# Two stacked attention layers on 8 cores: the first iteration written out, with the L1 folds between its stages

### What is the reference?

```python
def _cma(x1, x2, ...):                       # L0, twice: with ctx (a) and with fside (v)
    x1n, x2n = _ln(x1, ln1_g, ln1_b), _ln(x2, ln2_g, ln2_b)
    q, k, v = x1n @ Wq + bq, x2n @ Wk + bk, x2n @ Wv + bv
    attn = softmax(einsum('bqe,bke->bqk', q, k) * e ** -0.5)
    return einsum('bqk,bke->bqe', attn, v) @ Wo + bo
out = _cma(x, ctx, ...a) + _cma(x, fside, ...v) + x
y = _ln(out, ln_g, ln_b) @ fc_W + fc_b + out
# L1: no layer norm, keys are ctx
Q, K, V = y @ Wq + bq, ctx @ Wk + bk, ctx @ Wv + bv
return y + softmax(Q K^T * 512 ** -0.5) V @ Wo + bo
# x (32, 256, 512), ctx and fside (32, 256, 256), E = 512, all f32
```

### What was edited?

Each engine's program of iteration 0 is written out ahead of the loop, which now begins at iteration 1. The L1 folds stand between its stages in another order. Copies of u, copies of the bias rows and the weighing of the probabilities by the inverse sums go from VectorE to ScalarE. The column bk leaves the weight lines in memory (3,076 B to 3,072 B), comes with the vectors, and is put beside Wk on the chip by GpSimd. The load of batch item 0 goes ahead of the second half of qk of v. Some PSUM banks change their use.

```diff
-           for name, width in (("g1", 512), ("b1", 512), ("g2", 256), ("b2", 256), ("bq", 512), ("bv", 512))]
+           for name, width in (("g1", 512), ("b1", 512), ("g2", 256), ("b2", 256), ("bq", 512), ("bk", 512), ("bv", 512))]
...
-QK_WIDTH, VO_WIDTH = 512 + KEY_WIDTH, 256 + 512
+QK_WIDTH, QK_STRIDE, VO_WIDTH = 512 + 256, 512 + 256 + 8, 256 + 512
...
-        u_bank, small_bank, small_at = [A2, F2, F1], [A1, A1, F2], [0, 4, 0]
-        row_bank, fc_row_bank = {"v": F1, "1": N1}, F1
+        u_bank, small_bank, small_at = [A2, F2, F2], [A1, A1, A0], [0, 4, 0]
+        row_bank, fc_row_bank = {"v": N0, "1": F0}, F1
... sync
-            load_weights("qk", 1, "v", (0, 1))
+            load_weights("qk", 1, "v", (0,))
             load_batch(0)
+            load_weights("qk", 1, "v", (1,))
             load_weights("vo", 1, "v", (0, 1))
... tensor
             def fold_M(n, k):
+                pe.wait_ge(s["bk_ready"], n + 1)
...
-            for i, stages in ITERATIONS:
+            pe.wait_ge(s["xT0_split"], 1)
+            pe.wait_ge(s["xT1_split"], 1)
+            project(A0, "a", xT).then_inc(s["q_a_done"], 1)
+            turn_keys(0)
+            fold_u(0)
+            pe.wait_ge(s["m_copied"], 2)
+            project(A1, "v", xT).then_inc(s["q_v_done"], 1)
...
+            scores(A2, "a", kT["a"]).then_inc(s["s_a_done"], 1)
+            pe.wait_ge(s["O_split"], 2)
+            pe.wait_ge(s["row_step"], ROW_KEYS[1][-1])
+            fold_u(1)
+            fold_M_half(2, "1", 0)
...
+            scores(A0, "v", kT["v"]).then_inc(s["s_v_done"], 1)
+            fold_row("v")
+            fold_M_half(2, "1", 1)
+            pe.wait_ge(s["probs_a"], 1)
+            turn(A1, turned_probs("a")).then_inc(s["pT_a_done"], 1)
+            pe.wait_ge(s["probs_v"], 1)
+            turn(A2, turned_probs("v")).then_inc(s["pT_v_done"], 1)
+            pe.wait_ge(s["u_copied"], 2)
+            fold_O(2, "1", 0)
...
+            mix(A0, "a", rows_split["a"]).then_inc(s["c_a_done"], 1)
...
+            mix(A1, "v", rows_split["v"]).then_inc(s["c_v_done"], 1)
+            pe.wait_ge(s["M_split"], 3)
+            fold_O(2, "1", 1)
+            pe.wait_ge(s["c_a_split"], 1)
+            fold_m(2, "1")
+            pe.wait_ge(s["fc_row_step"], ND + 1)
+            pe.matmul(fc_row_bank[:, :], ones[:, :], u_part[:, :], start=True, stop=True).then_inc(s["row_done"], 1)
+            pe.wait_ge(s["c_v_split"], 1)
+            attention_out(A2, 0).then_inc(s["attn0_done"], 1)
+            attention_out(A1, 1).then_inc(s["attn1_done"], 1)
+            pe.wait_ge(s["row_copied"], 1)
+            turn_x(1)
+            pe.wait_ge(s["O_split"], 3)
+            fold_row("1")
+            turn_keys(1)
+            fold_u(2)
+
+            for i, stages in ITERATIONS[1:]:
... scalar
+            high_q("a", A0, 1)
+            high_k("a", N0, 1)
+            copy_u(0, "a")
+            high_k("v", N1, 1)
+            high_rows("a", a_hat, 1)
+            high_rows("v", v_hat, 1)
+            high_q("v", A1, 1)
+            copy_u(1, "v")
+            exponentials("a", A2, 1)
+            weigh("a", 1)
+            high_M(2, "1", (0, 1))
+            copy_row(bias_attn, row_bank["v"], 1)
+            exponentials("v", A0, 1)
+            weigh("v", 1)
+            high_M(2, "1", (2, 3))
+            high(flat(pT["a"], HI), A1[:, :], "pT_a", 1)
+            high(flat(pT["v"], HI), A2[:, :], "pT_v", 1)
+            scale_rows(2, "1", range(NE))
...
+            high_O(2, "1")
+            copy_row(bias_fc, fc_row_bank, 2)
+            high_x(1)
+            high_keys(1)
+            copy_row(bias_1, row_bank["1"], 3)
+            copy_u(2, "1")
... vector
+            dve.wait_ge(s["bk_ready"], 2)
             sum_raw_m(0, "a")
...
+            shift_queries(a, "a")
+            low_q("v", A1, 1)
+            softmax_bias("a", A2, 1)
             add_bias_row("v", "attn")
-            low_q("v", A1, a + 1)
-            take_moments_of_keys(n)
-            shift_queries(a, "a")
-            copy_u(1, "v")
-            copy_row(bias_attn, row_bank["v"], 1)
+            invert("a", 1)
+            shift_queries(a, "v")
+            split_M(2, "1", (0,))
+            softmax_bias("v", A0, 1)
+            invert("v", 1)
+            split_M(2, "1", (1,))
+            low(flat(pT["a"], LO), A1[:, :], flat(pT["a"], HI), "pT_a", 1)
+            low(flat(pT["v"], LO), A2[:, :], flat(pT["v"], HI), "pT_v", 1)
+            take_moments_of_keys(1)
+            low(flat(cT["a"], LO), A0[:, :], flat(cT["a"], HI), "c_a", 1)
+            low(flat(cT["v"], LO), A1[:, :], flat(cT["v"], HI), "c_v", 1)
+            take_moments_of_queries(1)
+            finish_moments(1)
... here as before: the row of fc, summed into u_part from raw_fc (fc_row_step)
+            split_O(2, "1")
+            copy_m(2, "1")
+            shift_queries(1, "a")
+            shift_queries(1, "v")
             add_bias_row("1", "1")
...
+            add_attention(0, 0, A2)
+            add_attention(0, 1, A1)
+            low_x(1)
+            dve.wait_ge(s["row_done"], 2)
             sum_rows(lambda e: WqT(2, e), lambda e: WkT(2, e, KEY_WIDTH)[:, C:KEY_WIDTH], "u_step", 2)
-            shift_queries(n, "v")
-            add_attention(a, 0, A2)
-            add_attention(a, 1, A1)
-            low_keys(n)
-            copy_m(2, "1")
-            copy_u(2, "1")
+            low_keys(1)
... gpsimd
+            def place_key_bias(n, k):
+
+                if n == 2:
+                    pool.wait_ge(s["G_done"], 1)
+                    pool.wait_ge(s["m_raw_step"], NE)
+                pool.tensor_copy(raw_qk[n % 2][:, :, QK_WIDTH:QK_WIDTH + 1],
+                                 column(k + "_bk").unsqueeze(2)).then_inc(s["bk_ready"], 1)
...
+            place_key_bias(0, "a")
+            place_key_bias(1, "v")
             spread_u(0, "a")
             normalise_batch(0)
             add_rows(0)
+            place_key_bias(2, "1")
+            add_rows(1, (0, 1))
             spread_u(1, "v")
-            add_rows(1)
+            add_rows(1, (2, 3))
+            fold_v_was_read(pool)
+            low_rows("a", a_hat, 1)
+            low_rows("v", v_hat, 1)
+            sum_raw_m(2, "1", (0, 1))
+            add_x_bias(0)
+            sum_raw_m(2, "1", (2, 3))
+            normalise_batch(1)
+            add_rows(2)
+            pool.wait_ge(s["fc_high"], 1)
...
```

More of the change, by code:

```diff
@@ L21 @@
 VECTORS = [(f"{k}_{name}", width) for k in ("a", "v")
-           for name, width in (("g1", 512), ("b1", 512), ("g2", 256), ("b2", 256), ("bq", 512), ("bv", 512))]
-VECTORS += [("1_bq", 512), ("1_bv", 512), ("ln_g", 512), ("ln_b", 512)]
+           for name, width in (("g1", 512), ("b1", 512), ("g2", 256), ("b2", 256), ("bq", 512), ("bk", 512), ("bv", 512))]
+VECTORS += [("1_bq", 512), ("1_bk", 512), ("1_bv", 512), ("ln_g", 512), ("ln_b", 512)]
 ROWS = (("attn", 0, 2), ("fc", 32, 1), ("1", 64, 1))
 KEY_WIDTH = 256 + 1
-QK_WIDTH, VO_WIDTH = 512 + KEY_WIDTH, 256 + 512
+QK_WIDTH, QK_STRIDE, VO_WIDTH = 512 + 256, 512 + 256 + 8, 256 + 512
 def build_kernel(nc, x, ctx, ctxT, fside, vectors, key_rows, rows, weights, fc_W, out):
@@ L98, in build_kernel @@
             for j in range(2):
-                raw_qk[j] = sb(f"raw_qk{j}", [P, NE, QK_WIDTH], on=folding)
+                raw_qk[j] = sb(f"raw_qk{j}", [P, NE, QK_STRIDE], on=folding)
                 raw_vo[j] = sb(f"raw_vo{j}", [P, NE, VO_WIDTH], on=folding)
@@ L114, in build_kernel @@
         rows_split, qT, pT, cT = ({"1": pair(n, "1")} for n in ("rows", "qT", "pT", "cT"))
-        sb("unused", [P, 544])
+        sb("unused", [P, 576])
         x_bias, o = (sb(n, [P, NT, D]) for n in ("x_bias", "o"))
@@ L148, in build_kernel @@
             columns_loaded key_row_loaded bias_rows_loaded fc_loaded ident_ready ones_ready
-            b2_spread b2_ready G_done H_done M_high M_split O_high O_split
+            b2_spread b2_ready bk_ready G_done H_done M_high M_split O_high O_split
             m_raw_step m_step m_done m_copied qk_first_ready qk_ready u_column_ready u_step u_done u_copied
@@ L270, in load_weights @@
             def load_weights(w, n, k, which):
-                target = {"qk": raw_qk, "vo": raw_vo}[w][n % 2]
+                target = (raw_qk[n % 2][:, :, 0:QK_WIDTH], raw_vo[n % 2][:, :, :])[w == "vo"]
                 for j, (first, end) in enumerate(pieces(w, k)):
@@ L441, in fold_M_half @@
                     mm = fold(G_of(n, j), lambda e: WqT(n, e)[:, j * P:(j + 1) * P], lambda e: WkT(n, e))
-                if half == 1:
-                    mm.then_inc(s["G_done"], 1)
+                mm.then_inc(s["G_done"], 1)
             def fold_O(n, k, j, chunks=range(NE)):
@@ L508, in _ @@
             fold_m(1, "v")
-            for i, stages in ITERATIONS:
+            pe.wait_ge(s["xT0_split"], 1)
[5 more added lines that the diff above has]
+            project(A1, "v", xT).then_inc(s["q_v_done"], 1)
+            pe.wait_ge(s["q_a_split"], 1)
```

(146 more changed lines are left out.)

33 lines of the change are left out of this document (removed).

### Where does the old version spend its time?

One profiled execution on the slowest core, in us unless ns is written; L12 is line 12 of the kernel. 1 busy time (PEld: TensorE's weight loads), 2 busy tenths in 40 slices (PEclk: granted clock), 3 DMA queues, 4 the chain that ended last, 5 costly groups with the idle time before them and its releaser, 6 DMA issues.

```text
span 228.4 us, 3423 instructions; the slowest of 8 cores (225.7 to 228.4 us)
## 1 busy us (share of the span) xinstructions
PE 208.3 (91%) x1188; PEld 170.7 (75%) x1188; DVE 162.9 (71%) x403; ACT 91.0 (40%) x204; POOL 110.9 (49%) x126
## 2 busy tenths in 40 slices
PE   8999949996399589999899999999999999989993
PEld 7755834883285167899699899899899989767972
DVE  0254699554943996998899888889894886666663
ACT  2144044383311193146561455453176163252330
POOL 1003098079995585066780556780464720581400
PEclk9999988999569979999999999999999999999999
DMA  6999999400006130003016002212000150000013
GB/s 133 278 300 303 330 313 329 137 0 3 1 1 147 36 91 3 1 0 95 0 22 162 3 3 89 96 20 72 0 4 0 49 138 0 0 3 1 0 46 138
DMA packets 9306, 19.13 MB, mean 84 GB/s; under 512 B 837, under 2 KB 4933, under 8 KB 9290
## 3 DMA queue, kind: packets, MB, share of 16 engines
q1 hardware_dynamic: 9290, 18.92, 27.7%
HBM read 16.82 MB, written 2.10 MB: 83 GB/s over the span
## 4 chain that ended last, share of the span: by engine, by line
PE 59%; DMA 10%; DVE 10%; POOL 9%; issue 4%; ACT 3%; SPq 3%; DVEq 0%; POOLq 0%; ACTq 0%
PE bank L348 36%; DMA t_x_in<-x 10%; PE bank L397 8%; PE bank L369 8%; PE bank L425 5%; SPq L274 2%; POOL t_row_part L1412 2%; DVE t_stats L991 2%; POOL t_m_term L1384 1%; POOL t_m_raw L1394 1%; ACT t_probs_v L737 1%; PE bank L461 1%; POOL t_rows_v L1352 1%; ACT t_probs L737 1%; ACT t_oT L703 1%
## 5 line engine op out<-in xcount | busy, mean ns | idle before, releaser
L425 PE MATMUL bank<-t_raw_qk 128*128 128x257 f32 (+1 forms) x96 | 25.1, 421 | 3.5 <-DVE t_bias_attn L1148 3.5
L425 PEld LDWEIGHTS bank<-t_raw_qk 128*128 128x128 f32 x96 | 19.9, 212 | 9.3 <-DVE t_bias_attn L1148 4.5
L425 PE MATMUL bank<-t_raw_vo 128*128 128x512 f32 x48 | 23.5, 635 | 1.6 <-DVE t_M L1121 1.1
L348 PE MATMUL bank<-t_Wfc,t_oT 128*128 128x512 f32 x96 | 23.7, 398 | 1.1 <-ACT t_oT L703 1.1
L348 PEld LDWEIGHTS bank<-t_Wfc,t_oT 128*128 128x128 f32 x96 | 17.6, 188 | 5.6 <-ACT t_oT L703 1.7
L425 PEld LDWEIGHTS bank<-t_raw_vo 128*128 128x128 f32 x48 | 9.2, 202 | 12.5 <-issue 9.7
L1376 POOL TENSOR_TENSOR t_y<-t_y,t_bias 128x512 f32<-128x512 f32 x6 | 7.6, 1288 | 15.2 <-DVE t_shift L967 15.2
L1345 POOL TENSOR_TENSOR t_o_rstd<-t_o_var,t_power 128x1 f32<-128x1 f32 x8 | 4.4, 553 | 18.9 <-DVE t_o_var L1017 9.7
L1324 POOL TENSOR_TENSOR t_rstd<-t_var,t_power 128x6 f32<-128x6 f32 x4 | 5.9, 1476 | 14.7 <-DVE t_var L1003 14.7
L397 PE MATMUL bank<-t_Wvo_a,t_cT_a 128*128 128x512 f32 x48 | 12.4, 394 | 0.0
L397 PE MATMUL bank<-t_Wvo_v,t_cT_v 128*128 128x512 f32 x48 | 12.3, 392 | 0.0
(11 more groups left out here) (225 smaller groups left out, 522.7 us busy)
## 6 DMA issues: line engine op xcount, KB each, us to landing
t_ctx_in<-ctx SPq DMA_DIRECT2D x8, 256.0 KB, 3.1
t_x_in<-x SPq DMA_DIRECT2D x4, 512.0 KB, 4.1
t_raw_qk<-qk_a SPq DMA_DIRECT2D x4, 384.5 KB, 7.1
t_raw_qk<-qk_v SPq DMA_DIRECT2D x2, 769.0 KB, 14.9
t_raw_qk<-qk SPq DMA_DIRECT2D x2, 769.0 KB, 16.4
t_raw_vo<-vo_a SPq DMA_DIRECT2D x2, 768.0 KB, 12.2
t_raw_vo<-vo_v SPq DMA_DIRECT2D x2, 768.0 KB, 18.4
t_raw_vo<-vo SPq DMA_DIRECT2D x2, 768.0 KB, 17.0
```

Source lines behind the costliest of these rows:

```text
L348: mm = pe.matmul(out, left(h, c), right(g, c), start=c == 0 and (h, g) == (HI, HI), stop=c == chunks - 1 and (h, g) == last)
L425: mm = pe.matmul(out, left(e), right(e), start=e == 0, stop=e == NE - 1)
```

### How fast was the old version?

| | |
|---|---|
| three timed runs | 230.88, 242.24 and 246.61 us (median 242.24) |
| profiled execution | 230.38 us, span of its slowest core 228.4 us |
| spans of the cores | 225.7 to 228.4 us, granted clock 0.961 to 0.977 |
| busy, share of the span | TensorE 91%, VectorE 71%, GpSimd 49%, ScalarE 40% |
| shares of the chain that ended last | TensorE 59%, DMA 10%, VectorE 10%, GpSimd 9% |

### What did the forecast say?

TensorE was taken to bound the first iteration only in part, waiting for VectorE and GpSimd while its clock fell. Terms 9 + 1.5 - 4 = 6.5 us less than 230.9 us; predicted 224.0 us, range 217.0 to 235.0 us.

### Did it help?

Slower: a run takes 5.8% more time than it did.

The kernel after the change took 244.61 us (median of 4 executions, 243.96 to 244.83) beside 236.87 us for the kernel before (4 executions, 230.88 to 246.61); the ratio is 1.058, with an interval of 1.051 to 1.065. The ratio is that of two executions of each kernel (244.44 and 244.77 against 230.88 and 231.50 us), the others being set aside as slow, but in all four of the kernel after two to four cores had a mean granted clock of TensorE of about 0.86, beside 0.96 to 0.97 on the others, and the ratio contains that. In two later comparisons of the same two kernels, in which no core stayed at a low clock, it took 236.55 against 232.63 us and 235.43 against 231.01 us: 1.017 both times (1.014 to 1.020 and 1.011 to 1.023).

The account below looks back on a forecast made before the run.

Parts of the forecast that it names:

- About 9 of 10.3 us of waits and low clock come back in the middle of iteration 0: First iteration, about 42 to 97 us: of 7.2 us of TensorE waiting and 3.1 us of clock, about 9 us return.
- The earlier load of x is worth 1.5 us: Prologue, held until 26 us by the load of x: loading it ahead of one 769 KB weight piece gains 1.5 us.
- Two new waits, for the fc row and for u of L1, take 4 us back, some low clock in the second: Before the attention output (fc row) and before iteration 1 (u of L1): an estimated 2 us each, the second partly low clock.
- Their price in clock: Low clock from the two new waits: part of the second's 2 us; in the adverse case 3 us for each clock fall.
- The strongest way to the other side: The two new waits grow to some 6 us each and each lowers the clock, 3 us per fall: about 236 us.
- The chances: Whole kernel: faster by over 2% 0.68, within 2% 0.19, slower by over 2% 0.13.

### Why was the prediction wrong?

The forecast was 224.0 us, faster by about 3%, in a range from 217 to 235 us. (Its own sum, 9 + 1.5 - 4 us off 230.9 us, gives 224.4 us.) The first measurement was 244.6 us against 236.9 us (231.2 us in the lower two of the four executions of the kernel before, to which the ratio is 1.058); two later comparisons of the same pair, on two chips, gave 236.6 against 232.6 us and 235.4 against 231.0 us, 1.7% slower. So the direction was wrong, and the time lay outside the range, by less than 2 us where no core stayed at a low clock and by 10 us where some did.

The main cause of the slower kernel, where no core stayed at a low clock, is that the change moved TensorE's waits, and the low clock that goes with them, instead of removing them. Core 0 of the first comparison shows it, from the beginning of iteration 0 to the turned rows of o. TensorE stood still there in five waits of 9.3 us together in the kernel before, and in five of 11.5 us in the kernel after, four of which (9.3 us) are for VectorE. Before, the granted clock was 0.86 in the 47.8 us up to the attention output and 1.00 in the 13.5 us behind it; after, it was 1.00 in 36.4 us and 0.69 in 27.8 us. With the fc sum moved ahead, the work between the fc row and the first projections of iteration 1 put into another order, and everything else of the change kept, the kernel took 226.95 us, beside 235.43 us for the kernel after and 231.01 us for the kernel before on the same chip (ratio to the kernel before 0.984, 0.977 to 0.990). The further 4 points of the first ratio go with the granted clock: in its profiled execution cores 2 to 5 spanned 241 to 243 us at mean clocks of 0.855 to 0.863, and cores 0, 1, 6 and 7 spanned 229 to 231 us at 0.963.

Point by point:

- *About 9 of 10.3 us of waits and low clock come back in the middle of iteration 0.* Right, and even too low. On core 0 both kernels begin iteration 0 at 40.7 us; the fold that waited 3.71 us and then took 5.84 us waits for nothing and takes 3.62 us, and TensorE begins the attention output at 77.06 instead of 88.51 us. An estimated 1.2 us more work is still before it (1.8 us of transposes and a row product to come, 0.6 us for the column m done), so that 10.3 us are won, although the new wait of 3.35 us for the fc row stands in this part. The forecast had left out two waits of the kernel before, 0.96 and 1.01 us.
- *The earlier load of x is worth 1.5 us.* Wrong. Iteration 0 begins at 40.69 against 40.74 us, since a weight load took the place of x: the products of Wv and Wo for v begin at 32.49 us, released by their load, against 32.18 us before. Alone on the kernel before, this edit gave a ratio of 0.9986 (0.9947 to 1.0025).
- *Two new waits, for the fc row and for u of L1, take 4 us back, some low clock in the second.* This is the step that failed. There were four: 3.35 us for the fc row, 2.31 us for the row of L1, 2.29 us for xT and 1.32 us for u of L1, 9.3 us in all, all released by VectorE; with the low clock of the next point they cost an estimated 16.5 us. The forecast named the first and the last and priced each alone, not as one queue: VectorE had to do fc sum, Wvo, four shifts, row, attention sums, xT and u sum in that order, and was behind TensorE at each wait. It also stood still 2.40 us before Wvo, for ScalarE, which had itself waited for the late fc sum. GpSimd is close behind as a limit: it finished its part of the row of L1 at 83.9 us, 2.3 us before VectorE came to it, and with the fc sum alone moved ahead TensorE's wait for that row grew to 6.2 us, VectorE itself waiting for GpSimd; that kernel took 233.95 us.
- *Their price in clock* was the larger miss. Between 85 and 100 us the granted clock was 0.60, and the first projection of iteration 1 took 5.67 instead of 3.31 us. From the attention output to the turned rows of o the kernel after needs 14.3 us more than before: 5.9 us are waits in that stretch, an estimated 1.2 us is the work that moved into it, and the remaining 7.2 us went with the low clock.
- *The strongest way to the other side* was that these waits grow to some 6 us each and lower the clock, at about 236 us, a time outside the stated range. Added up from its own terms (10.5 us gained, 12 us of waits, 6 us of clock) that way gives 238.4 us. That 236.6 and 235.4 us were measured is thus in part luck: the mechanism is the measured one, but with four waits of 9.3 us and not two of 12 us. The chances gave 0.19 to a time within 2%, which the two later comparisons show, and 0.13 to slower by over 2%, which the first shows.

The lasting 0.81 was not forecast at all. It is a level between TensorE's two (1.2 and 2.4 GHz): the half of the L1 fold took 4.38 us on core 5 and 3.62 us on core 0, a ratio of 0.83. On cores 4 and 5 it set in at about 31 us, on cores 2 and 3 at about 66 us; on the first pair it ended at about 190 us, on the second it lasted past 220 us. The Trainium skill, "TensorE: Matmul & The Clock Gate", Part 1, describes a peak-current limiter that takes a whole die to 13/16 of the clock. The height agrees (0.81). The reach agrees in some executions only: in the profiled one cores 2 to 5 had it and cores 0, 1, 6 and 7 not, and in another cores 6 and 7 alone were at a mean of 0.858, but in a third all of cores 4 to 7 were at 0.856 to 0.859. Its cause stays open: mean clocks that low were in all 4 executions of the kernel after in the first comparison, in none of 11 in the two later ones, and in none of 34 executions of the kernel before there. Two of the four executions of the kernel before in the first comparison took 242.24 and 246.61 us, and their clocks are not on record, so it may have been in both kernels there. The earlier load of x is not needed for it: with the load of x put back, one execution of seven had cores 0 to 3 at 0.81 to 0.82 and took 252.59 us. Whether it makes the 0.81 more likely where the kernel after showed it, and whether the denser TensorE work of 42 to 73 us does, was not tried.

### What carries over to other kernels?

When work is moved out of a hole in the bottleneck engine's program, follow the queue of the engine that feeds it to its end: list what it must deliver after the move, in its order, and set each item against the moment when the bottleneck asks for it. A wait of the bottleneck engine can cost twice, once as idle time and once as slow matmuls behind it (here 9.3 us and an estimated 7.2 us). A cheap repair to try is to reorder the feeding engine by who waits for what (here from 1.017 to 0.984 with all of the work kept). With all eight cores busy, read the granted clock of every core before a ratio is explained by the code.

### What did the runs show of the hardware?

In these rows VectorE operations on two operands from SBUF take over twice as long while GpSimd runs two-operand operations of its own. The addition of one bias row (1x512) took 1.63 us in the kernel after, beside GpSimd's split of Wfc, and 0.68 us in the kernel with the reordered tail, where GpSimd was idle; the first line is shown with VectorE's timeline above, and this is the second:

```profile
92.25 0.68 DVE L1156 TENSOR_TENSOR t_row_part<-t_row_part,t_bias_rows 1x512 f32<-1x512 f32 x1
```

GpSimd's timeline on core 0 of these two kernels, first the kernel after, then the reordered one:

```profile
83.87 6.29 POOL L1490 TENSOR_TENSOR t_Wfc<-t_raw_fc,t_Wfc 128x512 fp32r<-128x512 f32 x4
```

```profile
85.28 5.43 POOL L1489 TENSOR_TENSOR t_Wfc<-t_raw_fc,t_Wfc 128x512 fp32r<-128x512 f32 x4
94.44 0.56 POOL L1385 TENSOR_TENSOR t_o_rstd<-t_o_var,t_power 128x1 f32<-128x1 f32 x1 [3.73 <-PE bank L483]
```

The sums of x_hat times u on VectorE (the shifts) likewise took up to 1.77 us beside GpSimd's row additions, and 0.74 to 0.89 us with the fc sum alone moved ahead, where they ran beside GpSimd's scalings of one tensor operand. There GpSimd paid: its scalings of the two key inputs took 2.03 and 2.16 us, against 1.10 us each in the kernel after, where VectorE was idle for most of them. The Trainium skill, "SBUF — State Buffer", section "Who interferes with whom", says that a VectorE instruction with two SBUF inputs contends with GpSimd instructions that read SBUF; these rows agree, and show that either engine can be the slower one. It is part of why VectorE's queue ran behind in the kernel after: the four shifts took 5.9 us, against some 3 us at 0.75 us each. But it is not what the reordered tail won back, since the shifts took as long there (0.80, 1.75, 1.49 and 1.74 us).
